# Chosen attention values by products of one-hot rows in place of gathers from a table

### Which function is being tuned?

```python
# attention of block 0: 128 heads, each with two values per token
q    = einsum('bsd,hd->bhs', x, Wq);  keys = einsum('bsd,hd->bhs', x, Wk)
v    = einsum('bsd,ed->bse', x, Wv).reshape(B, S, 128, 2).transpose(0, 2, 1, 3)
k_idx = argsort(keys);  k_sorted, v_sorted = keys and v taken in that order
top_keys, bot_keys = k_sorted[..., -32:], k_sorted[..., :32]
top_vals, bot_vals = v_sorted[:, :, -32:, :], v_sorted[:, :, :32, :]
out = softmax(q * top_keys) @ top_vals  where q > 0, else softmax(q * bot_keys) @ bot_vals
attention = out @ Wo.T
# mixture of block 0: 64 experts, the 6 best of each token, up to 128 tokens for each expert
ye = (silu(xe @ w1.T) * (xe @ w3.T)) @ w2.T      # xe: the token rows of one expert
routed = for each token, the sum of its experts' rows ye, times their gates
x = x + attention + routed + shared expert
# block 1 (a linear attention and a ternary feed-forward network) follows
```

### What was edited?

The table of v and the 128 gathers go. Each chosen index is split by VectorE into its chunk of 128 tokens and its row within the chunk. SyncE stores the rows (bf16) to DRAM, and GpSimd issues a DMA for each batch and side that spreads the 4,096 row numbers over all 128 partitions. VectorE makes the one-hot matrix from it in place, by comparing with the partition's number. GpSimd splits v into three bf16 parts; TensorE multiplies 32 one-hot tiles of 128 x 128 a side with the three parts (192 products of 32 columns for a batch). ScalarE copies the wanted rows out of PSUM, and GpSimd masks by chunk and adds. The loads of the first four experts' weights are issued earlier. The slot search and the shared expert's products are interleaved with the new work in the order of the diff, and the token gathers wait for the last of the products, as the one-hot matrix lies where the tokens go.

```diff
 # SyncE
-                sp.wait_ge(s_v, (b + 1) * TPB)
-                sp.dma_start(val_tab..., vnat[:, tiles, :]).then_inc(s_vtab[b], 16)
+                sp.wait_ge(s_idx, b + 1)
+                for h4 in range(Q4):
+                    sp.dma_start(idx_dram[b, :, :, h4, :].rearrange("s g j -> g s j"),
+                                 idx_lo[HG * h4:HG * (h4 + 1), b, :, :]).then_inc(s_idxst[b], 16)
...
+            sp.wait_ge(s_qmp, 2)
+            for u in range(SLOTS):
+                weights(u, slice(0, 1))
             sp.wait_ge(s_kst, 16 * 2 * B)
...
             sp.wait_ge(s_qst, 16 * 2 * PARTS * Q4)
-            sp.wait_ge(s_qmp, 2)
-            weights(0, slice(0, 1))
             q_rows(slice(0, 1))
-            for u in range(1, SLOTS):
-                weights(u, slice(0, 1))
 # GpSimd
+            def split_v(b):
+                v = vnat[:, b * TPB:(b + 1) * TPB, :].rearrange("p t d -> p (t d)")
+                high, mid, low = vpart[b]
+                pool.wait_ge(s_v, (b + 1) * TPB)
+                nc.gpsimd.tensor_copy(high, v).then_inc(s_vsp, 1)
+                pool.wait_ge(s_vsp, 4 * b + 1)
+                nc.gpsimd.tensor_tensor(v, v, high, ALU.subtract).then_inc(s_vsp, 1)
+                pool.wait_ge(s_vsp, 4 * b + 2)
+                nc.gpsimd.tensor_copy(mid, v).then_inc(s_vsp, 1)
+                pool.wait_ge(s_vsp, 4 * b + 3)
+                nc.gpsimd.tensor_tensor(low, v, mid, ALU.subtract).then_inc(s_vsp, 1)
+            def spread_index(b):
+                pool.wait_ge(s_idxst[b], 16 * Q4)
+                if b:
+                    pool.wait_ge(s_vmm, 4 * b)
+                for side in range(2):
+                    nc.gpsimd.dma_start(onehot[:, side, :], idx_dram[b, side].rearrange("g a j -> (g a j)")
+                                        .partition_broadcast(P)).then_inc(s_bidx[2 * b + side], 16)
+            def pick_values(b):
+                pool.wait_ge(s_mask, b + 1)
+                pool.wait_ge(s_ev, 4 * b + 4)
+                nc.gpsimd.tensor_tensor(vsel, vsel, picked[:, b, :, :]..., ALU.mult).then_inc(s_pk, 1)
...
-            while done < FIRST:
-                value_gather(done)
-                done += 1
+            split_v(0)
+            spread_index(0)
+            split_v(1)
+            pick_values(0)
+            spread_index(1)
             pool.wait_ge(s_sidx, 1)
             pool.wait_ge(s_tab, 32)
+            pool.wait_ge(s_vmm, 8)
             for e in range(SLOTS):
                 token_gather(e)
-            while done < SECOND:
-                value_gather(done)
-                done += 1
+            pick_values(1)
             for e in range(E):
                 if e + SLOTS < E:
                     token_gather(e + SLOTS)
                 routed_add(e)
-                for _ in range(2 if e % 8 == 1 else 1):
-                    if done < NV:
-                        value_gather(done)
-                        done += 1
 # VectorE
+            def make_onehot(b, side):
+                dve.wait_ge(s_bidx[2 * b + side], 16)
+                nc.vector.tensor_scalar(onehot[:, side, :], onehot[:, side, :], const("slot"), None, ALU.is_equal)\
+                  .then_inc(s_oh, 1)
             for b in range(B):
                 ...
+                    if b == 1 and r >= 2:
+                        make_onehot(0, r - 2)
+                ... # index to row and chunk, transpose of the chunk, mask by chunk
             for r in range(CAP // 8):
                 c = slice(8 * r, 8 * r + 8)
                 link(nc.vector.max(slots[:, c], slotk))
                 if r < CAP // 8 - 1:
                     link(nc.vector.match_replace(slotk, slots[:, c], slotk, 0.0))
+                if r in (7, 8):
+                    make_onehot(1, r - 7)
 # TensorE
+            def values(b, n):
+                pe.wait_ge(s_oh, 2 * b + n // 2 + 1)
+                pe.wait_ge(s_vsp, 4 * b + 4)
+                if b or n >= 2:
+                    pe.wait_ge(s_ev, 4 * b + n - 1)
+                for j in range(HG // 2):
+                    g = HG // 2 * (n % 2) + j
+                    last = product(PS[6 + n % 2][:, 32 * j:32 * j + 32],
+                                   [(onehot[:, n // 2, P * g:P * (g + 1)],
+                                     vpart[b][a]...[:, :, :, g, :]) for a in range(PARTS)])
+                last.then_inc(s_vmm, 1)
...
+            for n in range(4):
+                values(0, n)
+            pe.wait_ge(s_ev, 3)
             ... # transposes of the slot keys
-            for i in range(NPAIR):
+            for i in range(3, NPAIR):
                 shared_up(i)
+            pe.wait_ge(s_skT, 1)
+            for n in range(4):
+                values(1, n)
+            pe.wait_ge(s_ev, 8)
             pe.wait_ge(s_slots, 1)
-            pe.wait_ge(s_skT, 1)
             nc.tensor.transpose(PS[6][:, 0:P], slots, ident)
 # ScalarE
             def place_values(g, group, first=False):
-                if first:
-                    act.wait_ge(s_vg0, 128)
-                else:
-                    act.wait_ge(s_vg, (g - 1) * 128 + 128)
+                act.wait_ge(s_vals, 1 if first else B)
```

More of the change, by code:

```diff
@@ L57 @@
 CONST = {}
-for _name, _n in (("ident", P), ("pdist", P), ("steps", P), ("heads", P), ("tokinv", NT), ("vrow", 4), ("slot", 1),
+for _name, _n in (("ident", P), ("pdist", P), ("steps", P), ("heads", P), ("tokinv", NT), ("chunk", TPB), ("slot", 1),
                   ("jdec", 1), ("hrow", NV4)):
@@ L72, in constants @@
         "tokinv": N - (p + P * np.arange(NT)[None, :]),
-        "vrow": H0 * np.array([[S - 1, 0, S + S - 1, S]]) + p,
+        "chunk": P * np.arange(TPB)[None, :],
         "slot": p,
@@ L86, in block_kernel @@
     tok_tab = nc.dram_tensor("tok_tab", (PAD, TAB), F32, kind="Internal").ap()
-    val_tab = nc.dram_tensor("val_tab", (N * H0, DV), F32, kind="Internal").ap()
+    idx_dram = nc.dram_tensor("idx_dram", (B, 2, HG, Q4, TOPK), BF16, kind="Internal").ap()
     q_dram = nc.dram_tensor("q_dram", (PARTS, 2 * Q4, B, HG, S), BF16, kind="Internal").ap()
@@ L115, in block_kernel @@
         nat_tmp = sb("nat_tmp", [P, 2, E])
+        idx_lo = sb("idx_lo", [P, B, 2, TOPK], BF16)
+        idx_hi = sb("idx_hi", [P, B, 2, TOPK])
+        picked = sb("picked", [P, B, 2 * HG, TPB], BF16)
         def const(name):
@@ L157, in block_kernel @@
         dkparts = v3(carve(PARTS * 64).bitcast(BF16), PARTS, B * 2 * TOPK)
-        vidx = carve(B * 2 * TOPK).bitcast(I32).rearrange("p (b s n) -> p b s n", b=B, s=2)
-        vidxT = carve(B * 2 * HG).bitcast(I32)
+        idx_row = carve(B * 2 * TOPK).bitcast(U32).rearrange("p (b s n) -> p b s n", b=B, s=2)
+        hiT = carve(B * 2 * HG)
         vals = carve(B * 2 * HG * DV).rearrange("p (k s g d) -> p k s g d", k=B * 8, s=2, g=4)
@@ L170, in block_kernel @@
         racc = [v3(carve(NT * D, at=sk_at + i * NT * D), NT, D) for i in range(2)]
+        ex_at = used[0]
         ex = v3(carve(4 * S), 4, S)
@@ L183, in block_kernel @@
         sgb = v3(carve(3 * S, at=nat_at), 3, S)
+        vsel = carve(S, at=nat_at + 3 * S).rearrange("p (k c d) -> p k c d", k=2 * HG, c=TPB)
         slotk = carve(S, at=nat_at + NT * D)
@@ L205, in block_kernel @@
         den_at = used[0]
-        absd = carve(DC * FF)
-        den = carve(4 * 4 * 4 * TPB, at=den_at).rearrange("p (k t c a) -> p k t c a", k=4, t=TPB, c=4)
+        den = carve(4 * 4 * 4 * TPB).rearrange("p (k t c a) -> p k t c a", k=4, t=TPB, c=4)
+        onehot = carve(2 * HG * P // 2, at=moe_at).bitcast(BF16).rearrange("p (s n) -> p s n", s=2)
+        absd = carve(DC * FF, at=moe_at + 2 * HG * P // 2)
+        last_part = moe_at + 2 * HG * P // 2 + DC * FF
+        vpart = [[carve(TPB * D // 2, at=last_part if (b, a) == (1, 2) else ex_at + (3 * b + a) * (TPB * D // 2))
+                  .bitcast(BF16) for a in range(PARTS)] for b in range(B)]
         w5 = carve(5 * DC * D, at=moe_at).rearrange("p (k c n) -> p k c n", k=5, c=DC)
@@ L285, in block_kernel @@
         s_dk = sem("dk_parts_ready")
-        s_vidx = sem("value_rows_ready")
+        s_idx = sem("value_index_split")
+        s_idxst = [sem(f"value_index_stored{b}") for b in range(B)]
+        s_bidx = [sem(f"value_index_spread{i}") for i in range(2 * B)]
+        s_vsp = sem("v_split_steps")
+        s_oh = sem("onehot_ready")
+        s_vmm = sem("values_in_psum")
+        s_ev = sem("values_copied")
+        s_pk = sem("value_pick_steps")
+        s_mask = sem("value_mask_ready")
+        s_vals = sem("values_ready")
         s_qpart = sem("q_parts_ready")
@@ L293, in block_kernel @@
         s_tab = sem("token_table_stored")
-        s_vtab = [sem(f"value_table_stored{b}") for b in range(B)]
         s_kst = sem("dk_stored")
@@ L298, in block_kernel @@
         s_qxl = sem("qx_loaded")
-        s_vg0 = sem("first_values_gathered")
-        s_vg = sem("values_gathered")
         s_xe = [sem(f"xe_gathered{i}") for i in range(4)]
@@ L420, in _ @@
             for b in range(B):
```

(112 more changed lines are left out.)

### What does the profiler show before the change?

One profiled execution on the slowest core, in us unless ns is written; L12 is line 12 of the kernel. 1 busy time (PEld: TensorE's weight loads), 2 busy tenths in 40 slices (PEclk: granted clock), 3 DMA queues, 4 the chain that ended last, 5 costly groups with the idle time before them and its releaser, 6 DMA issues.

```text
span 591.2 us, 8720 instructions
## 1 busy us (share of the span) xinstructions
PE 447.3 (76%) x2288; PEld 274.1 (46%) x2288; DVE 332.6 (56%) x905; ACT 212.7 (36%) x552; POOL 373.3 (63%) x354
## 2 busy tenths in 40 slices
PE   3930870688888877787787788889768979988967
PEld 1720420255555534454454454557633456655645
DVE  4899985144434444444444344453375676767874
ACT  1424220234433434234443344332047174443322
POOL 6057777777777877777777777763143602446764
PEclk9985895588988899889999888899968989999997
DMA  9501618257877888888887778882520000000002
GB/s 322 218 13 32 172 22 208 65 128 207 202 182 193 212 202 189 189 197 205 200 197 189 190 192 193 220 192 28 166 95 1 1 0 1 1 1 3 2 1 71
DMA packets 49983, 75.40 MB, mean 128 GB/s; under 512 B 14552, under 2 KB 31288, under 8 KB 49784
## 3 DMA queue, kind: packets, MB, share of 16 engines
q1 hardware_dynamic: 32968, 53.74, 30.2%
q0 software_dynamic: 16992, 21.38, 19.7%
HBM read 58.31 MB, written 15.99 MB: 126 GB/s over the span
## 4 chain that ended last, share of the span: by engine, by line
POOL 41%; PE 24%; issue 20%; DVE 6%; DMA 5%; ACT 4%; POOLq 0%; ACTq 0%; DVEq 0%
POOL big L554 20%; PE ps L1368 15%; POOL routed L568 10%; POOL big L561 10%; DMA routed<-big 3%; PE ps L1632 3%; PE ps L1651 3%; PE ps L1373 1%; DVE big L1345 1%; ACT big L835 1%; DVE big L976 1%; DVE big L973 1%; PE ps L1644 1%; DMA big<-routed 1%; DVE big L980 1%
## 5 line engine op out<-in xcount | busy, mean ns | idle before, releaser
L1368 PE MATMUL ps<-big 128*128 128x352 f32 (+4 forms) x768 | 231.4, 448 | 11.3 <-ACT big L759 8.8
L1368 PEld LDWEIGHTS ps<-big 128*128 128x128 f32 (+2 forms) x768 | 149.1, 204 | 71.6 <-issue 21.2
L554 POOL DMA_INDIRECT big<-val_tab,big x128 | 125.2, 978 | 60.0 <-issue 38.7
L568 POOL DMA_INDIRECT routed<-big x64 | 103.7, 1621 | 33.7 <-issue 16.2
L1373 PE MATMUL ps<-cst,big 128*128 128x128 f32 x144 | 31.0, 303 | 64.1 <-DMA big<-tok_tab,big 60.9
L1081 DVE SCALAR_TENSOR_TENSOR big<-big,ps 128x176 f32<-128x176 f32 x64 | 21.6, 337 | 101.6 <-ACT big L754 101.6
L561 POOL DMA_INDIRECT big<-tok_tab,big x64 | 62.1, 970 | 22.7 <-issue 17.7
L1089 DVE COPY big<-ps 88x256 f32<-88x256 f32 x64 | 26.9, 421 | 68.7 <-PE ps L1460 67.2
L749 ACT ACTIVATE big<-ps 128x256 f32<-128x256 f32 x64 | 24.6, 384 | 109.9 <-PE ps L1373 109.7
L1373 PEld LDWEIGHTS ps<-cst,big 128*128 128x128 f32 x144 | 17.2, 147 | 83.5 <-DMA big<-tok_tab,big 58.9
L1368 PE MATMUL ps<-xnT,big 128*128 128x512 f32 (+1 forms) x104 | 52.3, 661 | 2.1 <-ACT xnT L686 2.1
(11 more groups left out here) (183 smaller groups left out, 634.5 us busy)
## 6 DMA issues: line engine op xcount, KB each, us to landing
big<-in_w SPq DMA_DIRECT2D x64, 352.0 KB
big<-in_w SPq DMA_DIRECT2D x64, 160.0 KB
big<-q_dram SPq DMA_DIRECT2D x144, 32.0 KB
routed<-big POOLq DMA_DIRECT2D x2, 1152.0 KB
big<-val_tab,big POOLq DMA_INDIRECT x128, 2.3
big<-routed SPq DMA_DIRECT2D x4, 512.0 KB, 5.4
q_dram<-big SPq DMA_DIRECT2D x24, 64.0 KB
tok_tab<-xn SPq DMA_DIRECT2D x1, 1280.0 KB, 5.3
```

The costliest lines, as they stand in the source:

```text
L554: nc.gpsimd.indirect_dma_start(vals[:, group, side, c, :], None, val_tab, bass.IndirectOffsetOnAxis(ap=vidxT[:, col:col + 1], axis=0))\
L568: nc.gpsimd.indirect_dma_start(routed[e % 2], bass.IndirectOffsetOnAxis(ap=sidx[:, e:e + 1], axis=0), ye[:, e % 2, :], None, compute_op=AL ...
L1368: last = nc.tensor.matmul(o, w, m, start=(n == 0), stop=(n == len(pairs) - 1))
```

### How fast was the old version?

| what | value |
|---|---|
| time, median of 3 runs | 595.86 us |
| span of the profiled execution | 591.2 us |
| time by the engines' share: PE, PEld | 447.3 us (76%), 274.1 us (46%) |
| DVE, ACT, POOL | 332.6 us (56%), 212.7 us (36%), 373.3 us (63%) |

### What was predicted before the run?

The prediction took GpSimd's issue to bound the expert loop. From 595.9 us it took off 43 us in the loop and added 3 us ahead of it, giving 556 us, 8 times in 10 between 540 and 574.

### Faster or slower?

The edit saved 6.6% of the run time.

| | before | after |
|---|---|---|
| time, median | 594.83 us (592.76 to 596.78, 4 runs) | 556.07 us (553.18 to 559.83, 4 runs) |
| span of the profiled execution | 591.2 us | 552.9 us |
| first token gather, issued at | 99.19 us | 96.29 us |
| scatter-add of expert 0, issued at | 126.74 us | 124.26 us |
| scatter-add of expert 53, issued at | 373.58 us | 336.09 us |

The changed kernel takes 0.9345 of the time before (95% interval 0.9297 to 0.9394). The spans differ by 38.3 us: 35.0 us of that lie between experts 0 and 53, 2.5 us ahead of expert 0, and 0.8 us behind expert 53.

A forecast was written before the change was run, and what follows sets the result against it.

The forecast's parts named there:

- GpSimd's issue set the pace: In the expert loop, GpSimd back to back at 4.48 us between scatter-adds, 4.66 us mean; value gather and gap 1.28 us.
- The step that failed in the loop: Experts 0 to 53: 3.85 us an expert over a long run instead of 4.66, 43 us saved.
- the next limits: In the loop without value gathers: TensorE at 3.4 us an expert and the DMA engines at 3.6 us.
- The step that failed ahead of the loop: Before expert 0: new work mostly paid for by earlier weight loads and 51 gathers gone; first scatter-add about 3 us later.
- The 192 products with the one-hot tiles of batch 1: On TensorE ahead of the slot tokens: 0.12 us a weight load, about 23 us.
- The four one-hot passes: On VectorE ahead of the loop: at most 5.4 us each, half assumed, 11 us in all.
- The sum: Whole kernel: 595.9 us less 43 in the loop plus 3 ahead of it, 556 us.

### Why was the prediction right in the time and wrong in two of its terms?

**The main cause of the outcome.** GpSimd's time in the expert loop. Before, each expert cost GpSimd a token gather, a scatter-add and a value gather, 4.48 us back to back, and every eighth expert a second value gather, 4.66 us in the mean. With the value gathers gone it needs 3.2 us (0.99 + 1.60 and two gaps of 0.30), and the loop takes 4.00 us an expert: 53 x 0.66 = 35.0 of the 38.3 us by which the spans differ. Two runs show it from both sides. The kernel before with the last 77 of its 128 value gathers left out, and nothing else of the change, took 554.33 us (0.9372 of the time before; the change 0.9345). The changed kernel with 1.15 us of plain arithmetic on GpSimd put back for each gather, without any DMA, took 582.57 us in one execution, 4.54 us an expert, where the changed kernel by its ratio stands at 553.0 us. The prediction's step that GpSimd's issue set the pace held.

**The step that failed in the loop.** The prediction read 3.78 us an expert off the five experts that run without gathers at the end of the old loop, took TensorE (3.4 us) and the DMA engines (3.6 us) for the next limits, and set 3.85 us. The loop came to 4.00 us, and the 43 us of saving to 35.0. The limit that was left out is the landing of the scatter-adds. An expert's output buffer is one of two; the scale-out of an expert waits until the scatter-add of two experts earlier has landed, and the token gather and the scatter-add of the next round wait for that scale-out. In the mean over experts 2 to 52 a scatter-add's issue began 2.15 us after the start of its scale-out, and the scale-out that waited for its landing started 5.80 us after that (46 of 51 times): a round of 7.95 us over two buffers, 3.97 us an expert. In 205 us of the new loop the scale-outs waited 59.3 us for landings. With four output buffers, the same bytes and the same order, that wait fell to 0.3 us and the loop to 3.61 us an expert (532.86 us in all), with the DMA engines at 0.97 instead of 0.88. So neither they nor TensorE were at their limit at 4.00 us.

The page before could have told it: its line of the scale-outs (L759) has 43.1 us of idle time ended by "DMA routed<-big":

```profile
L759 ACT ACTIVATE big<-ps,big 128x256 f32<-128x256 f32 x64 | 30.3, 474 | 52.0 <-DMA routed<-big 43.1
```

The groups by line of GpSimd in the old kernel, its scatter-add (L568) and token gather (L561):

```profile
L568 POOL DMA_INDIRECT routed<-big x64 | 103.7, 1621 | 33.7 <-issue 16.2 <-ACT big L759 15.0 <-DMA routed<-big 2.5
L561 POOL DMA_INDIRECT big<-tok_tab,big x64 | 62.1, 970 | 22.7 <-issue 17.7 <-ACT big L759 5.1
```

The waits for landings hid behind GpSimd then: its scatter-adds and token gathers waited for scale-outs for only 15.0 and 5.1 us in the whole kernel, 2.1 and 0.3 us of that between 130 and 373 us, while value gathers were issued. And the five experts were a friendly sample: in the changed kernel experts 53 to 58 take (355.25 - 336.09) / 5 = 3.83 us as well, where the 53 ahead of them take 4.00. Why they are quicker is not shown.

The landing was shorter with less traffic: with 176 of some 888 KB an expert left out of the weight loads, and two buffers, the 5.80 us became 5.20 and the loop went to 3.69 us an expert (539.02 us in one execution). How the landing time splits between the queue's own order and the sharing of the engines was not measured.

**The step that failed ahead of the loop.** The prediction had the first scatter-add 3 us later than before; it came 2.5 us earlier. Two prices were too high. The 192 products with the one-hot tiles of batch 1 were set at 23 us, from the mean length of one bf16 weight load (0.12 us); they took 6.1 us, 32 ns for a load and a product, as the loads overlap. "PE's queue is a partial reorder window — it can pull LDWEIGHTS ahead of in-flight MATMULs", says the Trainium skill, TensorE: Matmul & The Clock Gate, section Architectural detail: the array is 16× 32×32, not 1× 128×128; the trace agrees, with 192 loads of 105 ns within 6.0 us. The four one-hot passes were set at 2.7 us each; they took 1.29 us. The Trainium skill, VectorE: DVE Perf Modes, section What auto-detection actually checks, says that an operation takes the four-fold mode if all its tensors are 16-bit with unit steps and its single source and its destination lie in SBUF with even or equal outermost sizes. Its section Side-by-side: where the cycles go for N=2048 bf16 gives that mode four elements a cycle at 0.96 GHz and some 150 cycles of start. By these figures 4,096 elements would take an estimated 1.2 us; the trace's 1.29 us is near that.

These two prices were some 22 us too high (16.9 for the products, 5.6 for the passes), but the loop did not start 22 us sooner than predicted, because the start of the loop hangs elsewhere. In the new kernel TensorE waits 5.8 us for the rows of q to come by DMA, and the first logits start at 109.17 us; in the old one they started at 109.50 us, right behind the first expert's product. From there both run alike, and the first scale-out starts at 122.24 and 122.83 us. The rest of the 2.5 us is GpSimd, which before came to the first scatter-add behind 17 value gathers. The old kernel without those 17, and with none of the new work, had its first scatter-add at 125.05 us.

**The sum.** 556 us were predicted and 556.07 measured. That they agree so closely is luck, as two errors cancel: 8.0 us too much saved in the loop, 5.5 us too little ahead of it. Behind expert 53 another 0.8 us were saved that the sum did not have, and the time before was 1.0 us lower in this set of runs than in the one that the sum began with.

### What carries over to other kernels?

When an engine that runs back to back is relieved, list every wait in the loop that the page already shows with idle time, also those that cost nothing yet, and work out each closed round (buffer freed, issue, landing, next use) divided by its number of buffers: here 7.95 us over two buffers make 3.97 us, where busy shares gave 3.6. Price pipelined instructions by how many of them fit into a stretch, not by the mean length of one record. Before the order of two issues is swapped, look at both rounds that the order serves: moving the scatter-add ahead freed one and slowed the other, and cost 24 us against the changed kernel (576.73 us; 553.0 us by ratio), while two more output buffers gained 20 us (532.86 us).

### What was not expected of the hardware?

- A gather of 8-byte rows holds GpSimd as long as one of 1,280-byte rows: 0.98 us against 0.97 us for 128 rows, with 0.30 us between instructions. An accumulating scatter of 128 rows of 1 KB holds it for 1.60 us.
- In one stretch of the new loop such a scatter had landed 5.5 us after its issue began, 3.9 us after its issue ended, with the DMA engines at 0.88 over the loop; in the mean of the 46 scale-outs that waited for one it was 5.8 us.
- 192 pairs of a 128x128 bf16 weight load and a product of 32 columns took 6.1 us.
